# Two mixture-of-experts layers, attention and quantised layers on one core: one slot list of 72 tiles replaced by two lists of 39

## The chip, the cores and the metric

The kernel runs on one core of a Trainium2 chip. The metric is the device time of one execution in microseconds (us), the median of the runs. TensorE (PE) does matrix products, VectorE (DVE) and ScalarE (ACT) elementwise work, GpSimd (POOL) elementwise work and the indirect transfers, and SyncE (SP) issues the plain transfers.

## The reference

The input is 4 x 1024 rows of 128 numbers, 4096 tokens. Two halves of three layers follow each other. In short:

```python
x = x + 0.5 * moe(norm(x)); x = x + attention0(norm(x)); x = x + 0.5 * moe(norm(x))
x = x + 0.5 * fp4_ffn(norm(x)); x = x + attention1(norm(x)); x = x + 0.5 * fp4_ffn(norm(x))

def moe(x):                      # same weights both times
    shared = sum of 2 dense experts   ffn_i(x)
    logits = x @ router_w.T + expert_bias
    rw, sel = top_k(logits, 2); rw = softmax(rw)
    return sum over the 2 chosen of rw_k * ffn_sel_k(x) + shared
# ffn(x) = (silu(x @ w1.T) * (x @ w3.T)) @ w2.T, hidden size 256, 8 routed experts
# fp4_ffn quantises x, the weights and the hidden row in blocks of 16 to a grid of 4 bits, hidden size 352
```

attention0 is causal with 16 heads of 8 over 1024 rows; attention1 has 16 heads of 64.

## The kernel before, in words

X stays in on-chip memory as 32 tiles of 128 tokens (NT = 32). The stages run one after the other, with a barrier and the clearing of semaphores (L34 to L38) between them: experts (`moe_stage`, L285, turn 0), attention0 (`attention0_stage`), experts (turn 1), quantised (`fp4_stage`, L852), attention1, quantised.

**Experts.** DVE normalises into XN (L620), PE turns the rows (L459), ACT and DVE split them into a high and a low part, and PE computes the router's logits (L465). Then two things run beside each other. The first is the shared experts: 32 chunks (8 groups of 512 tokens, 4 hidden pieces each). For chunk n PE does `shared_down(n)`, then `shared_gate_up(n + 2)` (L442, L429, L433), ACT the silu (L569), DVE the product `shared_hidden(n)` (L631). After every fourth chunk ACT copies the sum (L574), PE turns it (L448) and DVE adds it to X (`add_back`, L636). The second is the routing, on DVE between those products: the largest logit and the second largest (`largest`, L647), counts by a product with ones and with a triangle (L482, L483, on PE after chunk 0), the running position of each token in a list sorted by expert (L675 to L686), the destination of each token's two copies (`position`, L655), the gates (L689 to L692), and the expert that owns each tile of the list (L695 to L699). A list of 72 tiles of 128 slots holds both choices of all tokens, each expert's part padded to whole tiles. POOL waits for the destinations and the gates, writes the token's number and gate beside its row (`tag`), and sends the rows to DRAM with one indirect transfer for each of 32 tiles (`send`, L396), first choices, then, when these have landed, second choices.

**The loop over pairs of tiles.** SP loads quads of 4 tiles from DRAM into a ring of 4 buffers (L375), each when the results of the quad four earlier have left; nothing is loaded until both sends have landed (L369, L370). PE begins the loop when all 32 shared chunks are done. The order on PE is written by hand (L540): turn_hidden(r), at even r turn_rows(r / 2 + 2), gate_up(r + 2), down(r). DVE does keep_hidden(r) (L721), at even r low, hidden(r + 2) (L715). ACT scales each result by its gate and POOL scatters it to DRAM in token order (L415). After the last tile SP loads both results of every token back (L381, 4 parts of 2 transfers of 512 KB), and DVE adds the two (L736), adds the sum to X (L744) and measures for the next norm (L67).

**attention0.** DVE sets three buffers (L1778 to L1780), aggregates the statistics (L80) and takes the deviation from ACT (L1687), which has copied the weights before (L1685). Eight groups of rows w follow: PE turns (L1447) and projects the values of the group before (`project_values`, 12 products of 128 columns, L1457); ACT and DVE split. In the first maximum phase PE makes 36 score blocks of 128x512 (L1470) and DVE reduces each (L1732); the main loop begins behind it.

**Quantised.** 16 pairs of tiles. DVE quantises the inner rows of pair n and the hidden rows of pair n - 2 in one go (L782 to L791), POOL multiplies by the scale (L929, then L932), PE turns x (L992) and the hidden rows (L1010), does gate and up products (L1000) and the down products (L1018). The order on PE in one step (L1022) is turn_x(k + 1), turn_h(k - 1), gate_up(k + 1), down(k - 1); on ACT keep_x, keep_h, silu, normalise (L965).

Of the kernel before, what the change touches and what calls it, by code (L numbers as in the profile page):

```python
# [4 lines left out]
F32 = mybir.dt.float32  # L5
# [64 lines left out]
def emit_norm_statistics(nc, C, dve, act_sem, rstd_sem, step_sem, steps, mv, std, rstd, tmp, measured=False):  # L70
# [14 lines left out]
    nc.vector.tensor_scalar(tmp[:, 0:NT], mvv[:, :, 1], EPS, None, ALU.add).then_inc(rstd_sem, 1)  # L85
    dve.wait_ge(act_sem, 1)
# [179 lines left out]
SLOT_TILES = 72  # L266
SLOTS = SLOT_TILES * P
ROW = D + 2
QUADS = SLOT_TILES // QT
# [5 lines left out]
class MoeWeights:  # L275


    def __init__(self, nc, C, s):
        self.nc, self.d = nc, C["dram"]
        self.wh, self.wl = (s.sb(n, [P, E_ALL * GU], F32R) for n in ("wh", "wl"))  # L280
        self.w2 = s.sb("w2", [P, E_ALL * HC * D])
        self.rw, self.rb = s.sb("rw", [P, E_ROUTED]), s.sb("rb", [P, E_ROUTED])


def moe_stage(nc, C, name, Wt, turn):  # L285
# [15 lines left out]
    landed = lambda u, n: 16 * QT * (turn * uses(u) + n)  # L301
    NCHUNK = E_SHARED * HC
    ND = NW * NCHUNK
    with Scope(nc, name) as s:
        XN = s.sb("XN", [P, NT, ROW])
        before, slot_ids = s.sb("before", [P, P]), s.sb("slot_ids", [1, SLOT_TILES])
# [6 lines left out]
        one1, one2, cnt = s.sb("one1", [P, NT, 8]), s.sb("one2", [P, NT, 8]), s.sb("cnt", [P, NT, 8])  # L313
# [3 lines left out]
        below, owner = s.sb("below", [1, SLOT_TILES, 8]), s.sb("owner", [1, SLOT_TILES])  # L317
# [30 lines left out]
        back = [s.sem(f"back{u}") for u in range(PARTS)]  # L348
        added = s.sem("added")
# [5 lines left out]
        with nc.Block() as block:  # L355
            @block.sync
            def _(sp):
# [10 lines left out]
                sp.dma_start(xs_dram, d["c_pad"]).then_inc(padded, 16)  # L368
                sp.wait_ge(sent1, SENT)  # L369
                sp.wait_ge(sent2, SENT)  # L370
                for q in range(QUADS):
                    if q >= RING:

                        sp.wait_ge(y_sent[q % RING], landed(q % RING, q // RING))
                    sp.dma_start(xq[q % RING][:, :, :], xs_dram[q * W:(q + 1) * W, :].rearrange("(j p) c -> p j c", p=P)).then_inc(xq_loaded[q % RING], 16)  # L375
                for u in range(RING):
                    sp.wait_ge(y_sent[u], landed(u, uses(u)))
                for part in range(PARTS):
                    c = slice(part * NT * D // PARTS, (part + 1) * NT * D // PARTS)
                    for k in range(2):  # L380
                        sp.dma_start(YB[k][:, c], y_dram[k * TOKENS:(k + 1) * TOKENS, :].rearrange("(p t) c -> p (t c)", p=P)[:, c]).then_inc(back[part], 16)  # L381

            @block.gpsimd
            def _(pool):
                g_ = nc.gpsimd
                I32 = mybir.dt.int32

                def tag(k, gates):
# [1589 lines left out]
```

## Time and profile before

| what | value |
|---|---|
| median of 3 runs | 2267.09 us |
| lowest and highest run | 2263.54, 2269.77 us |
| the profiled execution's own time | 2251.47 us |
| its span, first to last instruction | 2249.7 us |
| mean granted TensorE clock | 0.897 of full speed |
| PE / DVE / ACT / POOL busy | 76 / 59 / 38 / 35 % of the span |

The times in the rows below are us from the start of the span. The profiled execution is 1.8 us longer than its span, and 0.7% below the median of the other runs. The share of an engine is an average over stages that differ; a stage has to be read on its own.

### The profile page before, as it was taken

To read this page: it belongs to the slowest core of one execution; us is meant where nothing else is said; L and a number is where in the kernel's file an instruction comes from. 1 tells how busy PE (TensorE), PEld (TensorE's weight loads), DVE (VectorE), ACT (ScalarE), POOL (GpSimd) and SP (SyncE) were. 2 spreads that over 40 slices of the span, in tenths; PEclk is the share of its full clock that TensorE was granted. 3 is DMA by queue.
4 is the path that set the end of the run, shared out by engine and by line. 5 is a ranking of instruction groups with operands and counts; after the bars stand their busy time and mean duration, and the time that the engine had idled before them with its cause. 6 is when DMAs were issued, how large, how long until landed. Compare 5 with 4: busy or idle time off the path is not lost. (4 is left out here: it accounts for less than half of the span.)

```text
span 2249.7 us, 30819 instructions
## 1 busy us (share of the span) xinstructions
PE 1715.5 (76%) x10482; PEld 1193.2 (53%) x10529; DVE 1316.4 (59%) x2471; ACT 855.7 (38%) x1319; POOL 787.6 (35%) x775
## 2 busy tenths in 40 slices
PE   3639882898989898899846398806758999999475
PEld 3416772544444444444444167704535888888354
DVE  5403445666666666666353034458978666664696
ACT  2203441355555555555521034403322444444232
POOL 2550551444335334433125505502321333334132
PEclk9859995799999999999958599958968999999798
DMA  5110222000000000000041102220010000000000
GB/s 200 36 60 5 75 68 93 1 1 1 1 1 1 1 1 1 1 1 1 1 160 38 57 5 74 68 91 0 0 39 1 2 0 0 0 0 1 1 0 38
DMA packets 36309, 63.14 MB, mean 28 GB/s; under 512 B 7556, under 2 KB 27972, under 8 KB 35140
## 3 DMA queue, kind: packets, MB, share of 16 engines
q1 hardware_dynamic: 27492, 43.70, 5.8%
q0 software_dynamic: 8704, 17.97, 2.4%
q8 instruction: 66, 1.08, 0.2%
q14 instruction: 47, 0.39, 0.1%
HBM read 41.60 MB, written 29.64 MB: 32 GB/s over the span
## 5 line engine op out<-in xcount | busy, mean ns | idle before, releaser
L1732 DVE TENSOR_REDUCE z_parts<-z_pM 128x4 f32<-128x512 f32 x576 | 377.9, 687 | 220.1 <-PE z_pM L1470 159.9
L1649 ACT ACTIVATE z_Pr<-z_pE 128x1024 f32<-128x1024 f32 (+3 forms) x384 | 305.7, 812 | 248.6 <-PE z_pE L1497 246.3
L1470 PE MATMUL z_pM<-z_K,z_Q 128*128 128x512 f32 x576 | 238.4, 453 | 16.0 <-DVE z_parts L1732 7.3
L1838 POOL TENSOR_SCALAR z_K<-z_K,k_headmask 128x512 fp32r<-128x512 f32 x124 | 191.7, 1566 | 126.0 <-DVE z_K L1722 126.0
L1497 PE MATMUL z_pE<-z_Q,z_K 128*128 128x512 f32 (+3 forms) x768 | 231.5, 384 | 0.9 <-ACT z_Pr L1649 0.6
L1329 POOL TENSOR_TENSOR a_pm<-a_Pn,k_mask 128x512 f32<-128x512 f32 x128 | 132.4, 1058 | 271.6 <-PE a_pT L1167 153.4
L415 POOL DMA_INDIRECT slot_results<-m_yq,m_xq x144 | 138.2, 960 | 239.2 <-ACT m_yq L597 207.4
L1497 PEld LDWEIGHTS z_pE<-z_Q,z_K 128*128 128x128 f32 x768 | 129.9, 189 | 135.2 <-issue 91.3
L1845 POOL TENSOR_SCALAR_AFFINE_SELECT z_Pr<-z_Pr 128x512 f32<-128x512 f32 x128 | 81.6, 637 | 326.9 <-ACT z_Pr L1649 326.9
L1510 PE MATMUL z_pO<-z_Pr,z_V 128*9 128x512 f32 (+3 forms) x1536 | 159.7, 488 | 9.6 <-ACT z_oT L1635 9.3
L442 PE MATMUL m_po<-m_h,s_w 128*128 128x512 f32 x128 | 75.2, 672 | 116.3 <-DVE m_h L631 56.8
L631 DVE TENSOR_TENSOR m_h<-m_sg,m_gu 128x512 f32<-128x512 f32 x64 | 43.9, 687 | 201.5 <-remote 98.5
L1470 PEld LDWEIGHTS z_pM<-z_K,z_Q 128*128 128x128 f32 x576 | 108.6, 193 | 81.0 <-DVE z_parts L1732 67.3
L396 POOL DMA_INDIRECT slot_rows<-m_XN,m_dest x128 | 123.5, 965 | 39.7 <-issue 38.4
L1260 DVE TENSOR_SCALAR a_kz<-a_pk,s_bqk 64x512 f32<-64x512 f32 x128 | 95.9, 749 | 44.3 <-PE a_pk L1149 41.8
L569 ACT ACTIVATE m_sg<-m_gu 128x512 f32<-128x512 f32 x64 | 38.2, 598 | 206.4 <-remote 110.4
L715 DVE TENSOR_TENSOR m_h<-m_sg,m_gu 128x512 f32<-128x512 f32 x72 | 49.5, 688 | 107.8 <-ACT m_sg L589 90.5
L1240 ACT ACTIVATE a_ab<-a_pA 128x512 f32<-128x512 f32 x64 | 38.3, 599 | 147.9 <-PE a_pA L1211 147.9
L442 PEld LDWEIGHTS m_po<-m_h,s_w 128*128 128x128 f32 x128 | 24.0, 208 | 128.0 <-DVE m_h L631 63.8
L589 ACT ACTIVATE m_sg<-m_gu 128x512 f32<-128x512 f32 x72 | 43.0, 598 | 108.5 <-PE m_gu L507 106.1
L1235 ACT ACTIVATE a_pt<-a_pT 128x1024 f32<-128x1024 f32 x64 | 65.6, 1025 | 45.6 <-PE a_pT L1167 45.6
L507 PE MATMUL m_gu<-s_wh,m_xqh 128*128 x144 | 65.3, 454 | 23.0 <-issue 21.8
(281 smaller groups left out, 3771.5 us busy)
## 6 DMA issues: line engine op xcount, KB each, us to landing
slot_rows<-in_c_pad SPq DMA_DIRECT2D x2, 4680.0 KB, 22.9
m_xq<-slot_rows SPq DMA_DIRECT2D x36, 260.0 KB
m_raw<-in_gu SPq DMA_DIRECT2D x2, 2048.0 KB, 8.7
m_XN<-slot_results SPq DMA_DIRECT2D x8, 512.0 KB, 6.7
m_raw<-slot_results SPq DMA_DIRECT2D x8, 512.0 KB, 7.4
slot_results<-m_yq,m_xq POOLq DMA_INDIRECT x144
k_X<-in_x SPq DMA_DIRECT2D x1, 2048.0 KB, 7.4
s_w<-in_w SPq DMA_DIRECT2D x2, 1024.0 KB, 9.9
```

The lines of the kernel that those rows point to most:

```text
L396: g_.indirect_dma_start(xs_dram, bass.IndirectOffsetOnAxis(dest[:, k, t:t + 1], 0), XN[:, t, :], None).then_inc(sent, 16)
L415: g_.indirect_dma_start(y_dram, bass.IndirectOffsetOnAxis(xq[q % RING][:, j % QT, D:D + 1].bitcast(I32), 0), yq[q % RING][:, j % QT, :], N ...
L442: mm(po[:, :], w2[:, o:o + D], h[n % 2][:, :], start=(i == 0), stop=(i == NCHUNK - 1)).then_inc(h_used, 1)
L1260: v.tensor_scalar(kz[r % 2][o, par, :], pk[o, :], Wt["bqk"][o, CH1 + r:CH1 + r + 1], None, ALU.add).then_inc(k_kept, 1)
L1329: g.tensor_tensor(pm[rr % 2][:, :, gg, :, :].rearrange("p h t b -> p h t b"), src.rearrange("p (h t) -> p h t", t=SEQ1).unsqueeze(3).to_br ...
L1470: last = mm(pM[n % 2][:, :].rearrange("p (h k) -> p h k", h=4), Q[G % RING][:, qt * P:(qt + 1) * P], K[G % RING][:, :, kb * P:(kb + 1) * P ...
L1497: last = mm(pE[e % 2][:, h - h0, lo:512], K[G % RING][:, h, kt * P:(kt + 1) * P], Q[G % RING][:, half * 512 + lo:half * 512 + 512], start= ...
L1510: last = mm(pO[32 * h:32 * h + DH0 + 1, lo:512], V[:, (G // 4) * KT + kt, 4 * (G % 4) + h, :], Pr[j % 4][:, h, lo:512], start=(kt == 0), s ...
L1649: a.activation(Pr[j % 4][:, h0:h0 + 2, lo:512], pE[e % 2][:, :, lo:512], ACT.Exp, scale=DH0 ** -0.5).then_inc(exp_done, 1)
L1732: v.tensor_reduce(parts[:, qt, kb, :], pM[n % 2][:, :].rearrange("p (h k) -> p h k", h=4), AX.X, ALU.max).then_inc(maxed, 1)
L1838: g_.tensor_scalar(K[G % RING][:, h, c], K4[:, c].bitcast(F32), headmask[:, h:h + 1], None, ALU.mult).then_inc(k_masked, 1)
L1845: g_.affine_select(blk, blk, [[0, 4], [1, P]], ALU.is_ge, 0.0, base=0, channel_multiplier=-1).then_inc(selected, 1)
```

## The change

- Two slot lists of 39 tiles, first and second choices: 78 tiles, 39 pairs, 20 quads (the last of two tiles) in place of 72, 36 and 18. The counting, ordering and owner steps are run once for each list. The first list's rows carry gate 1.0 and its results are multiplied by g1 where they are added.
- SP waits for the second send only at quad 9, loads the first list's results back at quad 13, ahead of that quad's load, and DVE adds them tile by tile in eight of the pairs. After the last tile only the second list's results come back.
- attention0: two of the three settings of buffers move from DVE to POOL, the third into the wait for the deviation; ACT does one square root of one column right after the copy of the weights; PE runs 24 idle bf16 products of 512 columns before it turns rows and 2 after each group; the value projections move into the maximum phase.
- Quantised stages: gate and up products before the turn of the hidden rows, and silu before the copy of them.

```diff
-SLOT_TILES = 72
+LIST_TILES = NT + E_ROUTED - 1
+SLOT_TILES = 2 * LIST_TILES
-QUADS = SLOT_TILES // QT
+QUADS = -(-SLOT_TILES // QT)
...
+def keep_busy(nc, C, bank, n):
+    for _ in range(n):
+        nc.tensor.matmul(bank, C["identb"][:, :], C["after_query"][:, :], start=True, stop=True, skip_group_check=True)
...
+    COUNT2, GATES_AT = 6, 6
+        ADD_FIRST = 30
...
                 sp.wait_ge(sent1, SENT)
-                sp.wait_ge(sent2, SENT)
                 for q in range(QUADS):
+                    if q == LIST_TILES // QT:
+                        sp.wait_ge(sent2, SENT)
                     if q >= RING:
                         sp.wait_ge(y_sent[q % RING], landed(q % RING, q // RING))
+                    if q == LIST_TILES // QT + RING:
+                        load_back(0)
...
                 for u in range(RING):
                     sp.wait_ge(y_sent[u], landed(u, uses(u)))
-                for part in range(PARTS):
-                    c = slice(part * NT * D // PARTS, (part + 1) * NT * D // PARTS)
-                    for k in range(2):
-                        sp.dma_start(YB[k][:, c], ...).then_inc(back[part], 16)
+                load_back(1)
...
-                tag(0, g1)
+                g_.tensor_copy(XN[:, :, D:D + 1].bitcast(I32), ids[:, 0, :].unsqueeze(2)).then_inc(tagged, 1)
+                g_.memset(XN[:, :, D + 1:D + 2], 1.0).then_inc(tagged, 1)
...
-                    if n == 0:
-                        pe.wait_ge(counted, 1)
+                    if n in (0, COUNT2):
+                        k = 1 if n else 0
+                        pe.wait_ge(counted, k + 1)
...
-                    if n == 3:
+                    if n == GATES_AT:
                         act.wait_ge(gap_ready, 1)
                         a.activation(ex[:, :], dif[:, :], ACT.Exp).then_inc(exp_ready, 1)
...
+                largest(L, m1, one1, 0)
+                shared_hidden(0)
...
+                shared_hidden(1)
+                order(0, 2)
                 shared_hidden(3)
                 position(one1, p1, 0)
+                owners(0, 4)
+                largest(L2, m2, one2, 1)
+                shared_hidden(5)
+                v.tensor_tensor(dif[:, :], m2[:, :], m1[:, :], ALU.subtract).then_inc(gap_ready, 1)
+                shared_hidden(6)
+                order(1, 7)
+                add_back(0)
+                shared_hidden(8)
+                position(one2, p2, 1)
...
+                shared_hidden(9)
+                owners(1, 10)
+                add_back(1)
+                for n in range(11, ND):
...
                     if r + 2 < PAIRS:
                         hidden(r + 2)
+                    if ADD_FIRST <= r < ADD_FIRST + NT // QT:
+                        i = r - ADD_FIRST
+                        dve.wait_ge(back[0][i * QT * PARTS // NT], 16)
+                        for t in range(i * QT, (i + 1) * QT):
+                            c = slice(t * D, (t + 1) * D)
+                            v.scalar_tensor_tensor(X[:, c], YB[0][:, c], g1[:, t:t + 1], X[:, c], ALU.mult, ALU.add).then_inc(first_added, 1)
+                dve.wait_ge(first_added, NT)
                 for part in range(PARTS + 1):
                     if part < PARTS:
-                        dve.wait_ge(back[part], 32)
-                        v.tensor_tensor(YB[0][:, c], YB[0][:, c], YB[1][:, c], ALU.add).then_inc(added, 1)
+                        dve.wait_ge(back[1][part], 16)
+                        v.tensor_tensor(X[:, c], X[:, c], YB[1][:, c], ALU.add).then_inc(added, 1)
...
-                    if part < PARTS:
-                        dve.wait_ge(added, 2 * part + 1)
-                        v.tensor_tensor(X[:, c], X[:, c], YB[0][:, c], ALU.add).then_inc(added, 1)
...
 # fp4_stage, ACT and PE
                     if gated:
                         keep_x(k + 1)
+                        silu(k + 1)
                     if down:
                         keep_h(k - 1)
-                    if gated:
-                        silu(k + 1)
...
                     if gated:
                         turn_x(k + 1)
+                        gate_up(k + 1)
                     if down_too:
                         turn_h(k - 1)
-                    if gated:
-                        gate_up(k + 1)
-                    if down_too:
                         down(k - 1)
...
 # attention0_stage, PE
                 pe.wait_ge(ready, 3)
+                keep_busy(nc, C, pM[1][:, :], 24)
                 pe.wait_ge(w_low, 1)
-                turn_rows(0)
-                for w in range(1, NW):
+                for w in range(NW):
                     turn_rows(w)
-                    project_values(w - 1)
+                    keep_busy(nc, C, pM[1][:, :], 2)
...
-                project_values(NW - 1)
...
                     max_unit(0, n)
+                    if n % 4 == 1 and n // 4 < NW:
+                        project_values(n // 4)
...
 # attention0_stage, ACT, DVE and POOL
                 a.activation(wh[:, :], raw, ACT.Copy).then_inc(w_high, 1)
+                a.activation(rec[:, 0:1], ident[:, 0:1], ACT.Sqrt)
...
-                v.memset(parts[:, :, :, :], -BIG).then_inc(ready, 1)
-                v.memset(pO[:, :], 0.0).then_inc(ready, 1)
-                v.memset(mw[:, :, :, :].bitcast(F32), 0.0).then_inc(ready, 1)
+                emit_norm_statistics(..., measured=True,
+                                     meanwhile=lambda: v.memset(pO[:, :], 0.0).then_inc(ready, 1))
...
+                g_.memset(parts[:, :, :, :], -BIG).then_inc(ready, 1)
+                g_.memset(mw[:, :, :, :].bitcast(F32), 0.0).then_inc(ready, 1)
```

## Rows read from the trace of the kernel before

**Rows 1.** The page's first part: busy time, share and instructions of each engine.

```profile
PE 1715.5 (76%) x10482; PEld 1193.2 (53%) x10529; DVE 1316.4 (59%) x2471; ACT 855.7 (38%) x1319; POOL 787.6 (35%) x775
```

**Rows 2.** Windows: stretch, us, busy PE, PEld, DVE, ACT, POOL, clock, DMA, GB/s.

```profile
100.00:136.00 36.00, 8.42 (x20) 4.97 (x18) 0.69 (x1) 1.79 (x3) 26.24 (x29) 0.59 0.16 51
...
158.00:200.00 42.00, 39.28 (x142) 26.24 (x143) 14.70 (x22) 11.85 (x20) 0.00 (x0) 0.93 0.10 26
...
220.00:280.00 60.00, 53.14 (x335) 44.60 (x334) 28.72 (x43) 25.27 (x59) 32.27 (x35) 1.00 0.26 73
```

**Rows 3.** Timeline of DVE, shared experts (start, length, idle before and releaser).

```profile
81.30 0.69 DVE L631 TENSOR_TENSOR m_h<-m_sg,m_gu 128x512 f32<-128x512 f32 x1 [1.55 <-issue]
83.54 0.69 DVE L631 TENSOR_TENSOR m_h<-m_sg,m_gu 128x512 f32<-128x512 f32 x1 [1.55 <-PE m_gu L433]
...
117.43 0.69 DVE L631 TENSOR_TENSOR m_h<-m_sg,m_gu 128x512 f32<-128x512 f32 x1 [18.29 <-remote]
...
159.49 0.69 DVE L631 TENSOR_TENSOR m_h<-m_sg,m_gu 128x512 f32<-128x512 f32 x1 [21.72 <-remote]
```

**Rows 4.** Timeline of POOL: the first send, the second's first, the last.

```profile
73.43 1.23 POOL L396 DMA_INDIRECT slot_rows<-m_XN,m_dest  x1 [0.69 <-POOL m_XN L391]
...
116.15 0.98 POOL L396 DMA_INDIRECT slot_rows<-m_XN,m_dest  x1 [0.31 <-issue]
...
155.38 0.96 POOL L396 DMA_INDIRECT slot_rows<-m_XN,m_dest  x1 [0.30 <-issue]
```

**Rows 5.** Line 715 in each turn's loop: count, shortest/median/longest ns, first and last start.

```profile
L715 DVE TENSOR_TENSOR m_h<-m_sg,m_gu x36: 686/687/689, 212.5 to 332.7; 128x512 f32<-128x512 f32 x36
...
L715 DVE TENSOR_TENSOR m_h<-m_sg,m_gu x36: 686/689/690, 1337.6 to 1459.0; 128x512 f32<-128x512 f32 x36
```

**Rows 6.** Timeline of all engines in the loop, an odd pair and the next turn.

```profile
295.85 0.36 SPq L375 DMA_DIRECT2D m_xq<-slot_rows  x1
...
296.43 0.69 DVE L721 COPY m_hT<-m_pm 128x512 f32<-128x512 f32 x1
...
297.40 1.10 PEld L527 LDWEIGHTS m_tp<-s_w,m_hT 128*128 128x128 f32 x8
...
298.96 0.60 PE L494 MATMUL m_tp<-k_ident,m_xq 128*128 128x128 f32 x4
```

**Rows 7.** Timeline of the end of the first experts stage.

```profile
344.27 0.33 SPq L381 DMA_DIRECT2D m_XN<-slot_results  x1
...
349.32 1.23 DVE L736 TENSOR_TENSOR m_XN<-m_XN,m_raw 128x1024 f32<-128x1024 f32 x1 [12.22 <-DMA m_raw<-slot_results]
...
352.00 1.23 DVE L736 TENSOR_TENSOR m_XN<-m_XN,m_raw 128x1024 f32<-128x1024 f32 x1 [0.18 <-DMA m_raw<-slot_results]
...
363.56 1.65 DVE L67 BATCH_NORM_STATS2 k_stats<-k_X 128x6 f32<-128x128 f32 x8
```

**Rows 8.** Timeline of the beginning of attention0.

```profile
372.64 1.16 ACT L1685 ACTIVATE s_wh<-z_Pr 128x1152 fp32r<-128x1152 f32 x1 [31.96 <-DMA z_Pr<-in_qkv_w]
...
373.82 1.28 ACT L1687 ACT_TABLE_LOAD   x1
...
377.73 2.18 PE L1447 MATMUL z_pE<-k_ident,z_Pr 128*128 128x128 f32 x8 [39.33 <-DVE z_Pr L1789]
```

**Rows 9.** Windows: attention0's eight groups, columns as in the second group.

```profile
377.00:404.00 27.00, 24.69 (x129) 23.04 (x130) 15.41 (x43) 11.24 (x19) 3.15 (x2) 0.63 0.00 1
```

**Rows 10.** Timeline of the first maximum phase: first reduction, first product of the main loop.

```profile
408.14 1.28 DVE L1732 TENSOR_REDUCE z_parts<-z_pM 128x4 f32<-128x512 f32 x2
...
442.91 1.39 PE L1497 MATMUL z_pE<-z_Q,z_K 128*128 128x512 f32 x2
```

**Rows 11.** Timeline of two steps of the first quantised stage.

```profile
1626.38 0.76 ACT L957 ACTIVATE f_sg<-f_gp 128x704 f32<-128x704 f32 x1 [1.47 <-PE f_upp L1000]
...
1628.22 0.88 DVE L897 TENSOR_TENSOR f_src<-f_sg,f_upp 128x704 f32<-128x704 f32 x1
...
1635.48 0.88 DVE L897 TENSOR_TENSOR f_src<-f_sg,f_upp 128x704 f32<-128x704 f32 x1
```

More of the change, by code:

```diff
@@ L300, in moe_stage @@
     uses = lambda u: len(range(u, QUADS, RING))
-    landed = lambda u, n: 16 * QT * (turn * uses(u) + n)
+    tiles_of = lambda q: min(QT, SLOT_TILES - q * QT)
+    held = lambda u: sum(tiles_of(q) for q in range(u, QUADS, RING))
+    landed = lambda u, n: 16 * (turn * held(u) + min(QT * n, held(u)))
     NCHUNK = E_SHARED * HC
     ND = NW * NCHUNK
+    COUNT2, GATES_AT = 6, 6
     with Scope(nc, name) as s:
         XN = s.sb("XN", [P, NT, ROW])
-        before, slot_ids = s.sb("before", [P, P]), s.sb("slot_ids", [1, SLOT_TILES])
+        before, slot_ids = s.sb("before", [P, P]), s.sb("slot_ids", [1, LIST_TILES])
         ids, restart = s.sb("ids", [P, 2, NT]), s.sb("restart", [P, E_ROUTED * NT])
@@ L347, in moe_stage @@
         PARTS = 4
-        back = [s.sem(f"back{u}") for u in range(PARTS)]
-        added = s.sem("added")
+        back = [[s.sem(f"back{k}{u}") for u in range(PARTS)] for k in range(2)]
+        first_added, added = s.sem("first_added"), s.sem("added")
+        ADD_FIRST = 30
         YB = [XN[:, :, :].rearrange("p t c -> p (t c)")[:, 0:NT * D], raw[:, 0:NT * D]]
@@ L492, in turn_rows @@
                     need(pe, q_low, q)
-                    for j in range(QT):
+                    for j in range(tiles_of(q)):
                         last = nc.tensor.transpose(tp[0][:, j * P:(j + 1) * P], xq[q % RING][:, j, 0:D], ident[:, :])
@@ L645, in _, with largest @@
                 rankv = rank[:, :].unsqueeze(1).to_broadcast([P, NT, 8])
-                def largest(src, m, one):
+                def largest(src, m, one, k):
                     st.done(v.tensor_reduce(m[:, :], src[:, :, :], AX.X, ALU.max))
@@ L684, in _ @@
-                st.count(v.tensor_tensor(base[:, :], cum[:, :], tiles[:, :], ALU.subtract))
-                st.done(v.tensor_tensor(pos[:, :, :], pos[:, :, :], pm[:, NT * 8:2 * NT * 8].rearrange("p (t e) -> p e t", e=8), ALU.add))
-                st.done(v.tensor_tensor(pos[:, :, :], pos[:, :, :], base[:, :].unsqueeze(2).to_broadcast([P, 8, NT]), ALU.add))
+                order(0, 2)
                 shared_hidden(3)
                 position(one1, p1, 0)
+                owners(0, 4)
+                largest(L2, m2, one2, 1)
@@ L692, in _ @@
                 v.tensor_tensor(g2[:, :], g1[:, :], ex[:, :], ALU.mult).then_inc(gates_ready, 2)
-                shared_hidden(4)
-                position(one2, p2, 1)
-                st.done(v.tensor_tensor(below[:, :, :], cum[0:1, :].unsqueeze(1).to_broadcast([1, SLOT_TILES, 8]),
-                                        slot_ids[:, :].unsqueeze(2).to_broadcast([1, SLOT_TILES, 8]), ALU.is_le))
-                st.done(v.tensor_reduce(owner[:, :], below[:, :, :], AX.X, ALU.add))
-                shared_hidden(5)
-                v.tensor_scalar(own[:, :], owner[:, :], float(E_ROUTED - 1), None, ALU.min).then_inc(owners_ready, 1)
-                for n in range(6, ND):
+                shared_hidden(9)
+                owners(1, 10)
+                add_back(1)
+                for n in range(11, ND):
                     shared_hidden(n)
@@ L1688, in _ @@
                 act.wait_ge(ready, 3)
-                high_rows(0)
-                for w in range(1, NW):
+                for w in range(NW):
                     high_rows(w)
-                    keep_values(w - 1)
                     if w in (4, 5):
```

91 lines of the change are left out of this document (54 added, 37 removed).

## The prediction

> **What bounds the kernel now.** I read the page's first part, then windows over the stages, then timelines. TensorE is busy for 76% [rows 1], an average that hides three very different stretches of an experts stage [rows 2]. In the loop over pairs PE is busy 53.1 of 60 us and DVE 28.7: PE sets the pace. Behind the sends, from 158 to 200, PE runs the shared chunks nearly without a gap. Between them, from 100 to 136, PE, DVE and ACT all stand nearly idle while POOL is busy for 26.2 of 36 us. That stretch is the strangest thing in the profile. Products of the shared experts come 2.24 us apart at first; but the tenth starts at 83.54, and the fifteenth only at 159.49, where 76 us would have held 34 [rows 3]. It lies inside the stream of POOL's 64 indirect transfers, one each 1.27 us from 73.4 to 156.3 with one break of a few us between the lists [rows 4], begins some 10 to 12 transfers into it and ends with it. In the loop the same kind of transfer leaves nearly as often, yet PE stays at 53.1 of 60. So I read: an unbroken stream of sends nearly stops the shared experts. Both turns show it.
>
> The end of an experts stage is bound by transfers and DVE together: from the first load back at 344.27 to the last measurement at 365.2, 20.9 us [rows 7]. The start of attention0 waits for the weights, then for a table load on ACT, then runs at a granted clock of 0.63, mostly its lower level of 1.2 GHz [rows 8, 9]. A quantised step is bound by DVE: 7.26 us from product to product, with silu done at 1627.14 and the product at 1628.22, so 1.08 us of slack [rows 11].
>
> **The change, part by part.** Costs are for both turns where two are named.
>
> *Three more pairs.* 35 intervals of the loop take 120.2 us in the first turn and 121.4 in the second, 3.43 and 3.47 a pair [rows 5]. Nothing hides a pair, since PE sets the pace. Three pairs each: 10.3 + 10.4 = **+20.7**. The half quad at the end saves two turns of a tile at most, below 1 us.
>
> *The end of the stage.* Four transfers in place of eight, and one addition in place of two for each part. DVE had an addition of 1.23 us each [rows 7]; four fewer are 4.9 us. The first part needs one transfer, not two, issued some 0.4 us apart; I take 0.7 us for its earlier landing. Parts came 2.7 us apart (349.32, 352.00) with two transfers each, so with one about 1.35, faster than the 1.2 + 1.6 us that DVE then needs. So -5.6 a turn, **-11.3**. Bounds -4.9 and -7 a turn.
>
> *The first list's load back at quad 13.* Four transfers of 512 KB now stand ahead of the load of quad 13 on SP's queue. That load has no slack: a quad is issued at 295.85 and its first turn starts at 298.96, 3.1 us later, with nothing buffered [rows 6]; the quad's own wait for its buffer makes it late by design. Two MB at the rate above (1 MB in 2.7 us) are 5.4 us, and the four issues add over 1 us. PE's order is fixed: behind turn_rows(13) stand gate_up(24) and down(22), which do not need quad 13, and they wait too. I take +6 a turn, **+12**. Bounds: 0, if the rings interleave, and +10, if the clock falls to its lower level in the gap, too. What would hide it is a queue other than SP's; there is none.
>
> *DVE's additions in the loop.* 32 of 128x128, four in each of eight pairs. The nearest rows are 128x128 measurements at 0.2 us apiece (eight in 1.65) and the 128x512 product at 0.69 [rows 7, 3]; I take 0.25, so 1.0 us a pair. They stand behind hidden(r + 2) and ahead of keep_hidden(r + 1). In an odd pair the copy ends at 297.12 and the down product starts at 297.40 [rows 6]: 0.28 us of cover, so 0.75 are lost in four pairs. Even pairs have a turn of rows in the way and more cover. +3 a turn, **+6**. Bounds 0 and 8 x 1.0.
>
> *Routing and shared experts.* The first send no longer waits for g1: perhaps 2 us earlier. That by itself gives nothing back, since the sends end some 56 us before the loop's first product at 212.5 [rows 5], and the slow stretch only moves. Added are some twelve small DVE instructions of up to half a product's elements (0.35 us each, about 4), and a wait of DVE for the second count, which PE makes behind gate_up(8), about 2.5: together three products of 2.24 us fewer when the slow stretch begins, and they have to be made behind it. Second destinations would be ready near 95, long before POOL wants them at 116.15 [rows 4]. 6.7 - 2 gives 4 to 5; I take +4 a turn, **+8**. Bounds -2 and +9 a turn. SP's earlier loads of quads 0 to 3 gain nothing, since PE makes all 32 chunks first. The other counts and memsets are hidden by POOL's waits.
>
> *attention0.* Memsets off DVE and the early square root gain nothing: ACT copies the weights until 373.80, as soon as they land, and the table load of 1.28 us follows that copy in either kernel [rows 8]. PE's 24 idle products of 512 columns are, by estimate, 427 ns each at 1.2 GHz and half of that at 2.4; from about 372.8 they end near 380, 2 us behind the 377.73 at which rows could be turned [rows 8]. In return the eight groups lose 96 value products from their chain, and then DVE's four normalisations and one split, 1.8 us a group, set the pace where the groups took over 3 us each [rows 9]: -10. The value products move into the maximum phase, 34.8 us long before, in which DVE is busy for 36 reductions of 0.64 us, 23 us [rows 10]; 1.35 us of PE for each of eight groups at full clock delays DVE a little, or twice that at the lower clock: +4. Sum with the 2 lost: about -4 at a low clock, and -8 to -10 if the idle products keep it high. I take **-8**. Bounds -16 and +3.
>
> Here a rule bears. The profile gives the stage a clock of 0.63 though PE is busy 24.7 of 27 us [rows 9], and the clock falls in pauses. By the Trainium skill, "TensorE: Matmul & The Clock Gate", "What's actually happening", the lower state is the default and activity releases it, which would carry the full clock past the groups; by it alone the term would be nearer -16 and the sum 8 us less.
>
> *Quantised stages.* Silu comes earlier by the 1.4 us of turn and wait that gate_up passes, but DVE's product has slack already [rows 11]; only the last steps and those at the lower clock gain. Against it, PE now has nothing between turn_h and down while ACT copies. **-3** in both stages. Bounds -9 and +6.
>
> **Sum:** 20.7 - 11.3 + 12 + 6 + 8 - 8 - 3 = +24.4. Against the profiled execution's 2251.5 that is 2275.9; it stands 15.6 us under the median of the runs, 2267.1, on which the same sum gives **2291.5**. About 0.3%, 6.8 us, is what a measurement here can tell from no change.
>
> **Rivals.** *The loop hides its new work.* Rings interleave the load back and the additions find cover, and the shared experts lose nothing: 24.4 - 12 - 6 - 8 = -1.6, 2265.5; with the clock gain of attention0 in full, 2257.5. For it: DVE is busy below half of the loop. Against it: 3.1 us of slack with none to spare, and PE's fixed order. Chance 0.22, somewhat over a third of it (0.08) below the bound of faster.
>
> *The slow stretch shrinks* (the other side). If what stops the shared experts is not the stream of sends but how both sends are waited for, the second list's half, 42 us, is freed, since SP now waits for sent2 only at quad 9. It held about two products where 19 fit, so 36 us a turn would go: 24.4 - 72 = -48, 2219. It decides at the start of the second send, 116.15: a product each 2.24 us behind it. For it: the loop sends nearly as often and is not slowed. Against it: there too SP waits for landings, and the onset comes within the first list. Beside this stands the Trainium skill, "SBUF — State Buffer", "Who interferes with whom": PE and ACT never wait on anyone, and a DMA never contends with a compute engine. By that rule the sends cannot be the cause, which speaks for this rival; the idle of 18 to 22 us ahead of DVE's products speaks against it. With partial forms, chance 0.12.
>
> *The change's two lists have no early part at all:* the loads of list one are early but unused, as costed above; no chance of its own.
>
> **How the numbers follow.** The forecast, slower, has 0.66; its own range is 2277 to 2306, from terms that are off by some 14 us together. The range 2248 to 2308 takes in the first rival with its clock gain and the upper bounds, and leaves the second rival out. Faster: 0.12 + 0.08 = 0.20. Within 0.3%: 0.14 of the first rival and 0.01 of the forecast, 0.15. Slower: 0.65.
>
> **What would show it.** 39 pairs at 3.43 to 3.5 us; a gap of about 6 us on PE before turn_rows(13), with the load's landing as its releaser; in eight pairs near the end 3.8 us rather than 3.45 on average; about 15 us from the last load back to the last measurement; the shared experts' slow stretch with the same two ends, and the loop starting some 4 us later. If PE shows no gap at quad 13, the largest doubtful term is gone. If products come each 2.24 us beside the second send, the forecast is wrong altogether.

## The result and the profile after

Ten runs of the changed kernel have a median of 2280.88 us (2271.65 to 2292.86), ten runs of the kernel before, on the same chip, 2262.69 us (2255.90 to 2269.77). The ratio is 1.0079, with a 95% interval of 1.0058 to 1.0100: slower by 18 us, forecast +24.4. The profiled execution has a span of 2275.4 us against 2249.7.

Stage by stage, between the two profiled executions (+25.7 us in all):

| stretch | first turn | second turn |
|---|---|---|
| start of the experts stage to the loop's first product | +3.4 | +0.6 |
| loop, first product to last | 120.3 to 142.0, +21.8 | 121.4 to 146.8, +25.4 |
| last product to last measurement | -6.8 | -7.4 |
| attention0, from DVE's first instruction | -8.0 | |
| quantised stages | -1.1 | -2.4 |
| attention1 | -0.4 | |

The rows sum to +25.1; the rest lies between the stages. The two quantised stages stand in the columns in their order.

The shares of the engines say nothing of this; PE stands at 76% as in [rows 1]:

```profile
PE 1737.4 (76%) x10647; PEld 1202.1 (53%) x10697; DVE 1338.6 (59%) x2565; ACT 863.2 (38%) x1342; POOL 799.3 (35%) x789
```

**The slow stretch is where it was.** The windows that answer to [rows 2], same columns:

```profile
100.00:136.00 36.00, 9.27 (x16) 4.98 (x16) 2.15 (x4) 0.60 (x1) 26.26 (x29) 0.50 0.26 80
158.00:200.00 42.00, 40.38 (x147) 27.09 (x146) 14.01 (x21) 12.54 (x21) 0.00 (x0) 0.95 0.00 0
220.00:280.00 60.00, 52.82 (x338) 45.24 (x337) 28.81 (x43) 25.39 (x59) 31.59 (x33) 1.00 0.26 72
```

The shared experts' products on DVE (L631 is now L656), as [rows 3], and POOL's sends (L396 is now L414), as [rows 4]:

```profile
101.02 0.69 DVE L656 TENSOR_TENSOR m_h<-m_sg,m_gu 128x512 f32<-128x512 f32 x1 [8.55 <-remote]
...
128.27 0.69 DVE L656 TENSOR_TENSOR m_h<-m_sg,m_gu 128x512 f32<-128x512 f32 x1 [16.92 <-remote]
...
150.69 0.69 DVE L656 TENSOR_TENSOR m_h<-m_sg,m_gu 128x512 f32<-128x512 f32 x1 [21.74 <-remote]
```

```profile
73.14 1.19 POOL L414 DMA_INDIRECT slot_rows<-m_XN,m_dest  x1 [37.55 <-DVE m_dest L703]
...
115.99 0.98 POOL L414 DMA_INDIRECT slot_rows<-m_XN,m_dest  x1 [0.32 <-issue]
...
155.13 0.96 POOL L414 DMA_INDIRECT slot_rows<-m_XN,m_dest  x1 [0.30 <-issue]
```

SP no longer waits for the second send before it loads, and products come 20 us apart as before. One such chunk, the twelfth, inside the stretch, all engines but POOL ("remote" means that the wait ended with a signal, but that the profile finds no instruction that ended shortly before and could have sent it):

```profile
93.06 0.40 PE L453 MATMUL m_gu<-s_xh,s_wl 128*128 128x512 f32 x1
...
93.75 0.40 PE L457 MATMUL m_gu<-s_xh,s_wl 128*128 128x512 f32 x1
...
105.77 0.63 PE L457 MATMUL m_gu<-s_xh,s_wl 128*128 128x512 f32 x1
...
121.88 0.60 ACT L594 ACTIVATE m_sg<-m_gu 128x512 f32<-128x512 f32 x1 [26.77 <-remote]
...
129.01 1.22 PE L466 MATMUL m_po<-m_h,s_w 128*128 128x512 f32 x1 [22.61 <-DVE m_h L656]
```

The reader is to see an order. PE runs two chunks ahead, so the chunk has to be counted: the twelfth gate product ends at 93.5 and the twelfth up product at 94.2 (the one that ends at 106.4 is the thirteenth's). ACT, idle for 26.8 us, starts on the twelfth gate only at 121.9, and DVE on the up product only at 128.3; PE waits for DVE. From 106.4 to 121.9 PE and ACT do nothing and DVE makes one addition of 0.69 us, at 110.65. What comes late is the news that TensorE is done, by 28 and 34 us, and for the thirteenth up product, which DVE takes at 150.69, by 44. The ends of products are modelled, but not to tens of microseconds. In the other direction nothing is late: DVE's product ends at 128.96 and PE starts at 129.01. The kernel before has the same up products late by 10 to 34 us from the twelfth to the sixteenth.

**The loop has one hole.** Its products (L715 is now L756), as [rows 5], and quad 13 (SP's load back is L390, the quad's load L402):

```profile
L756 DVE TENSOR_TENSOR m_h<-m_sg,m_gu x78: 686/687/690, 215.9 to 1495.7; 128x512 f32<-128x512 f32 x78
```

```profile
292.21 1.76 SPq L390 DMA_DIRECT2D m_XN<-slot_results  x4
...
294.01 8.41 SPq L402 DMA_DIRECT2D m_xq<-slot_rows  x2
...
302.36 1.11 PE L519 MATMUL m_tp<-k_ident,m_xq 128*128 128x128 f32 x4 [7.02 <-DMA m_xq<-slot_rows]
...
304.50 0.63 PE L532 MATMUL m_gu<-s_wh,m_xql 128*128 x1
```

Issued at 294.01, the quad is turned at 302.36: 8.4 us where [rows 6] has 3.1. PE idles for 7.0 us, and comes back with products of 0.63 us where 0.39 is usual in the loop, the lower level of the clock (1.2 GHz). The windows give a granted clock of 0.50 from 303.0 to 306.6 and of 0.98 from 309 to 312. Two products of L756 are 12.8 us apart here and 15.7 in the second turn, where the neighbours at that place take 4.5: +8.3 and +11.2. In the second turn the quad is issued at 1429.57, 2.8 us behind the first load back, and turned at 1439.45; PE idles for 9.5 us.

**The end of the stage**, as [rows 7] (the addition L736 is gone, L785 adds to X):

```profile
368.35 1.76 SPq L390 DMA_DIRECT2D m_raw<-slot_results  x4
...
372.72 2.42 DVE L785 TENSOR_TENSOR k_X<-k_X,m_raw 128x1024 f32<-128x1024 f32 x2 [10.00 <-DMA m_raw<-slot_results]
...
380.42 3.19 DVE L67 BATCH_NORM_STATS2 k_stats<-k_X 128x6 f32<-128x128 f32 x16
```

From the first load to the end of the measurements 15.3 us in place of 20.9.

**attention0**, as [rows 8] (timeline) and [rows 9] (windows):

```profile
391.37 6.66 PE L293 MATMUL z_pM<-k_after_query,k_identb 128*128 128x512 bf16 x23 [27.36 <-DVE z_pO L1828]
...
397.86 0.60 PE L1490 MATMUL z_pE<-k_ident,z_Pr 128*128 128x128 f32 x4
```

```profile
391.00:395.00 4.00, 3.63 (x10) 1.50 (x12) 0.73 (x2) 2.77 (x4) 2.35 (x1) 0.57 0.05 14
395.00:415.00 20.00, 15.53 (x81) 9.20 (x79) 16.19 (x47) 7.73 (x13) 3.40 (x3) 1.00 0.01 1
415.00:450.00 35.00, 30.00 (x138) 22.61 (x139) 25.70 (x38) 8.65 (x14) 20.50 (x9) 0.80 0.00 0
```

The idle products run at half clock at first, then the groups have a granted clock of 1.00. From DVE's first instruction to the first maximum's reduction 27.3 us pass rather than 38.9, and from there to the end of the stage 3.6 us more. The settings of buffers, 1.9 us ahead of the aggregation before, have left DVE, but the norms begin 8.1 us behind DVE's first instruction where it was 8.0: the gain lies behind them, from the first norm to the first reduction, 19.2 us in place of 30.9.

**Quantised**, as [rows 11]:

```profile
1647.37 0.76 ACT L1003 ACTIVATE f_sg<-f_gp 128x704 f32<-128x704 f32 x1 [2.72 <-PE f_upp L1045]
...
1649.98 0.88 DVE L943 TENSOR_TENSOR f_src<-f_sg,f_upp 128x704 f32<-128x704 f32 x1
...
1657.24 0.88 DVE L943 TENSOR_TENSOR f_src<-f_sg,f_upp 128x704 f32<-128x704 f32 x1
```

Silu is done 1.85 us ahead of the product instead of 1.08, and the step is 7.26 us as before.

### The profile page after: what moved, and what is told of

It is laid out like the page before. It is cut to its first block and busy times, and to the rows that moved or that the text cites. A ratio compares the mean times of both kernels' runs of the same rounds, so it can differ in the third digit from the quotient of the medians.

```text
span 2275.4 us, 31453 instructions
## 1 busy us (share of the span) xinstructions
PE 1737.4 (76%) x10647; PEld 1202.1 (53%) x10697; DVE 1338.6 (59%) x2565; ACT 863.2 (38%) x1342; POOL 799.3 (35%) x789
## 5 line engine op out<-in xcount | busy, mean ns | idle before, releaser
L439 POOL DMA_INDIRECT slot_results<-m_yq,m_xq x156 | 149.5, 958 | 278.9 <-ACT m_yq L622 249.4
L414 POOL DMA_INDIRECT slot_rows<-m_XN,m_dest x128 | 124.0, 969 | 112.2 <-DVE m_dest L703 73.8
L656 DVE TENSOR_TENSOR m_h<-m_sg,m_gu 128x512 f32<-128x512 f32 x64 | 44.0, 687 | 179.9 <-remote 120.0
L756 DVE TENSOR_TENSOR m_h<-m_sg,m_gu 128x512 f32<-128x512 f32 x78 | 53.6, 688 | 108.2 <-ACT m_sg L614 87.5
L532 PE MATMUL m_gu<-s_wh,m_xqh 128*128 x156 | 72.0, 462 | 20.7 <-issue 19.6
```

The lines of the kernel that those rows point to most:

```text
L414: g_.indirect_dma_start(xs_dram, bass.IndirectOffsetOnAxis(dest[:, k, t:t + 1], 0), XN[:, t, :], None).then_inc(sent, 16)
L439: g_.indirect_dma_start(y_dram, bass.IndirectOffsetOnAxis(xq[q % RING][:, j % QT, D:D + 1].bitcast(I32), 0), yq[q % RING][:, j % QT, :], N ...
```

## The experiments

Four parts of the theory were in dispute: the hole at quad 13, the additions, the price of lists and of the rest apart, and above all what stops the shared experts. Each ratio is against runs of the kernel before on the same chip, whose median was 2260.5 to 2265.9 in all of them.

**The lists alone.** The changed kernel with `fp4_stage` and `attention0_stage` of before.

> The kernel after with attention0 and the quantised stages as before: the two lists alone. Theory (the two traces of the whole change read by stage: +3.4, +21.8, -6.8 in the first experts stage, +0.6, +25.4, -7.4 in the second): +37 us against the kernel before, with 39 pairs and a gap of about 8 to 11 us on PE at quad 13. Rival (the two profiled executions differ by chance of the chip and the lists cost only their three pairs less the shorter end): +9 us.

2289.58 us (4 runs), ratio 1.0111 (1.0074 to 1.0148), +24 us, between the two expectations. Slower by more than the whole change, but by less than the sum of the lists' terms (+35). Its loops take 141.2 and 148.0 us with the same hole (12.2 and 13.6 us at quad 13), and its attention0 762.7 us, as before.

**The rest alone.** The kernel before with attention0 and the quantised stages of the changed one.

> The kernel before with only the changes of attention0 and of the quantised stages. Theory: -8.0 in attention0, -1.1 and -2.4 in the quantised stages as between the two traces, so -11.5 us. Rival (attention0's gain hangs on what clock the stage begins with, which the new experts stage changed): between -4 and -7.

2240.45 us (5 runs), ratio 0.9901 (0.9871 to 0.9931), -25 us, twice what was expected. Its profile shows attention0 at 756.4 us from DVE's first instruction to the next stage's against 764.6 (762.7 of them from the aggregation on), and the quantised stages 2.8 and 3.0 shorter: 14 us. The other eleven are not in the stages that were changed. Its span is 12.8 us under the first profile of the kernel before and 25.9 under the second (below).

**The load back behind quad 13's load.**

```diff
-                    if q == LIST_TILES // QT + RING:
-                        load_back(0)
                     sp.dma_start(xq[q % RING]..., rows_of...)
+                    if q == LIST_TILES // QT + RING:
+                        load_back(0)
```

> The kernel after with load_back(0) issued behind the load of quad 13 in place of ahead of it. Theory (the gap is queueing on SP's ring behind 2 MB): quad 13 is turned 3 us after its issue again, quad 14 is issued later than its buffer is free but with cover for part of it, so both gaps of 8.3 and 11.2 us shrink to under 3 us each, 13 to 19 us less than the kernel after. Rival (the 2 MB slow every transfer of the loop, whatever their place in the queue): the gap moves to quad 14 and the time falls by less than 5 us.

2272.60 us (10 runs), ratio 1.0036 (1.0016 to 1.0055): 8 to 10 us less than the changed kernel, between the two expectations in time, though the gap moved to quad 14 as the rival said. The timeline of SP's issues and of the turns tells why:

```profile
294.33 1.93 SPq L390 DMA_DIRECT2D m_XN<-slot_results  x4
...
297.51 0.60 PE L519 MATMUL m_tp<-k_ident,m_xq 128*128 128x128 f32 x4
...
305.24 3.46 SPq L400 DMA_DIRECT2D m_xq<-slot_rows  x2
...
308.12 1.12 PE L519 MATMUL m_tp<-k_ident,m_xq 128*128 128x128 f32 x4 [4.03 <-DMA m_xq<-slot_rows]
```

Quad 13 is turned on time (297.51), but PE then waits 4.0 us for quad 14. The products there are 9.9 us apart in the first turn, and 6.2 with 5.3 behind it in the second. The hole moved one quad and shrank; it did not go.

**The load back one part behind each of quads 13 to 16.**

```diff
+                    part = q - LIST_TILES // QT - RING
+                    if 0 <= part < PARTS:
+                        load_back(0, [part])
```

> The changed kernel with the first list's load back cut in four: one part of 512 KB behind the load of each of quads 13 to 16, in place of four parts ahead of quad 13. Theory (2 MB in a row on SP's queue are what makes a quad late; half a MB fits into the 3.1 us between a quad's issue and its turn, or nearly): no interval of the loop over 7 us, loops of 132 to 134 us in both turns where the changed kernel's took 142.0 and 146.8, so 2280.9 - 19 = about 2262. Rival (each part still delays the next quad by its whole 1.35 us and its issue, four times): intervals of 6 us at four quads, about 8 to 9 us less than the changed kernel in all, as with the whole load one quad later.

2261.40 us (10 runs), ratio 1.0004 (0.9986 to 1.0023). The loops take 134.4 and 132.6 us, and no interval is over 5.7 us. Timeline of the same place:

```profile
300.46 0.36 SPq L400 DMA_DIRECT2D m_xq<-slot_rows  x1
...
300.86 0.51 SPq L390 DMA_DIRECT2D m_XN<-slot_results  x1
...
303.58 0.66 PE L520 MATMUL m_tp<-k_ident,m_xq 128*128 128x128 f32 x4
```

The theory holds, with its number: by the two ratios, 2 MB in a row ahead of a load that has no slack cost the changed kernel 17 us, all of its loss.

**The additions behind the loop.**

```diff
-                    if ADD_FIRST <= r < ADD_FIRST + NT // QT:
-                        ... four additions of 128x128 ...
+                for i in range(NT // QT):
+                    ... the same four additions, after the loop ...
                 dve.wait_ge(first_added, NT)
```

> The kernel after with the 32 additions of the first list all behind the loop, ahead of the second list's. Theory of the prediction (they cost 0.75 us in four odd pairs): the loop shortens by 3 us a turn, and the additions fit into DVE's idle time before the last load lands, so 6 us less. Rival (they found cover in the loop, as the unchanged pair times from pair 30 on say): within 2 us of the kernel after.

2285.86 us (4 runs), ratio 1.0106 (1.0059 to 1.0152), against 1.0079 of the changed kernel: nothing gained, and the theory's 6 us less did not come. From pair 30 on the last eight intervals sum to 26.9 and 25.8 us without the additions and 27.8 and 28.2 with them, so they cost 0.9 and 2.4 us; and at the end they cost 5.4 us a turn. They belong in the loop.

**The kernel before, profiled again.**

> The kernel before, unchanged, profiled once more: the profiled execution shown first took 2251.5 us while the runs of the same kernel have a median of 2265.9. If its stages differ by more than 2 us anywhere (attention0 above all, whose clock was 0.63 in the beginning), that is where runs of this kernel vary, and the idle products take that variation away; if the profile is again near 2251, profiled runs of this kernel are shorter than the others and stage differences against it understate what the runs show.

2264.54 us, span 2262.8, 13.1 us more than the first profile of the same code. Its loops take 124.3 and 126.3 us where the first had 120.3 and 121.4, the way to the loops is 2.6 us longer, the first quantised stage 2.8; attention0 is 0.7 shorter. In the loops it is single intervals (7.5, 8.3 and 6.2 us where 4.5 to 5.3 is usual), at other places each time. So executions of one kernel scatter by 5 us a loop, the first profile was a lucky one, and a difference of 3 us in a loop or in the way to it, from two profiles, proves nothing. attention0 scatters less: 760.2 to 763.6 us from its aggregation in six profiles with its old form, 756.4 to 757.6 in seven with the new one.

**Pauses between the sends.** A fill of a tile that nobody reads, and a wait for it, behind every send; otherwise the kernel before.

```diff
+        idle = s.sb("idle", [P, 384])          # 128, 4 in the others
                     for t in range(NT):
                         g_.indirect_dma_start(xs_dram, ...).then_inc(sent, 16)
+                        g_.memset(idle[:, :], 0.0).then_inc(paused, 1)
+                        pool.wait_ge(paused, k * NT + t + 1)
```

> The kernel before, with a fill of 128x384 on POOL and a wait for it behind every send, so one send each 1.9 us rather than 1.27; the sends then end near 198 rather than at 156. Theory (an unbroken stream of one indirect transfer per 1.27 us is what holds back TensorE's completions, and at the loop's mean rate of one per 1.72 us it does not): the shared products keep coming each 2.24 us through the stream, all 32 are done by about 150, and the loop's first product follows the last send at about 205 rather than 212.5: 7 us a turn less, ratio 0.993. Rival (it is each send that costs TensorE some time, or the sends being under way at all): the slow stretch lasts as long as the sends, to 198, and the loop begins near 250, about 75 us slower in all, ratio 1.033.

> The same with a fill of 128x128, about 0.3 us: one send each 1.57 us, sends end near 177. Theory, if the threshold lies above 1.57 us: the slow stretch stays, a little milder, and the time is within 15 us of the kernel before; if it lies below: shared products each 2.24 us, first product of the loop near 185, about 50 us faster in all, ratio 0.977. Rival: the slow stretch lasts to 177 and the loop begins near 232, about 40 us slower.

> The kernel before with a fill of 128x4 and a wait behind every send: a send each 1.33 to 1.37 us rather than 1.27 (1.45 with a fill of 128x128). Theory (a threshold of the rate between 1.27 and 1.45): the slow stretch is there, perhaps milder, later or shorter, time between 2195 and 2260. Rival (another instruction between two indirect transfers is what matters, whatever the rate): no slow stretch, sends end near 162, first product of the loop near 174, 14 us less than with the fill of 128x128: about 2174.

| fill | a send each | last send | last shared product | loop's first product | time | ratio |
|---|---|---|---|---|---|---|
| none | 1.27 us | 155.4 | 200.9 | 212.5 | 2262.7 | 1 |
| 128x4 | 1.36 | 160.2 | 186.5 | 198.1 | 2223.7 | 0.9834 (0.9802 to 0.9866) |
| 128x128 | 1.46 | 168.0 | 136.2 | 181.2 | 2187.4 | 0.9691 (0.9656 to 0.9726) |
| 128x384 | 1.67 | 180.4 | 135.5 | 193.7 | 2216.7 | 0.9806 (0.9780 to 0.9831) |

A fill of 0.22 us on an engine that was the only busy one, and the kernel is 3.1% faster. With the fill of 128x128, POOL's and DVE's timelines:

```profile
75.84 0.96 POOL L397 DMA_INDIRECT slot_rows<-m_XN,m_dest  x1 [0.28 <-POOL m_idle L398]
76.80 0.22 POOL L398 MEMSET m_idle<- 128x128 f32 x1
77.30 0.96 POOL L397 DMA_INDIRECT slot_rows<-m_XN,m_dest  x1 [0.28 <-issue]
```

```profile
100.82 0.69 DVE L634 TENSOR_TENSOR m_h<-m_sg,m_gu 128x512 f32<-128x512 f32 x1 [1.57 <-issue]
...
103.06 0.69 DVE L634 TENSOR_TENSOR m_h<-m_sg,m_gu 128x512 f32<-128x512 f32 x1 [1.55 <-issue]
```

and the window of [rows 2]'s first line: PE, idle there for 28 of 36 us before, never stops.

```profile
100.00:136.00 36.00, 36.00 (x141) 24.61 (x140) 12.73 (x19) 11.88 (x20) 28.00 (x51) 1.00 0.13 43
```

With the fill of 128x4 the stretch is milder (DVE's timeline; DVE idle for 4 to 13 us where it was 20, and in between for 2 to 4):

```profile
106.06 0.69 DVE L634 TENSOR_TENSOR m_h<-m_sg,m_gu 128x512 f32<-128x512 f32 x1 [7.21 <-remote]
...
120.25 0.69 DVE L634 TENSOR_TENSOR m_h<-m_sg,m_gu 128x512 f32<-128x512 f32 x1 [8.58 <-remote]
...
123.12 0.69 DVE L634 TENSOR_TENSOR m_h<-m_sg,m_gu 128x512 f32<-128x512 f32 x1 [2.19 <-PE m_po L445]
```

Three things follow. The stream of sends is the cause, since only the pauses in it were added. It is its pace and not the lack of another instruction between two sends, since the same fill and wait with 4 columns only soften it. The step lies between 1.36 and 1.46 us a send in this kernel; beyond it, a longer pause only makes the sends end later (my expectation of 1.9 us for 384 columns was too high, and the loop came 11 us earlier than expected for it). The fill's tile also shifts the place of other tiles in on-chip memory; that was not varied by itself. What the sends and TensorE's completions share was not tried and stays open.

By the Trainium skill, "SBUF — State Buffer", "Who interferes with whom", PE and ACT wait for nobody and a DMA does not contend with a compute engine. The section is on access to on-chip memory, and so far the trace agrees: the products themselves are not stretched (0.63 us at the lower clock in the stretch shown above). But the signals behind them come up to 44 us late, so the rule does not clear the sends, and the measurement decides.

**The changed kernel, paced** with the same fill of 128x128, and then with the load back spread as well.

> The changed kernel with the same fill of 128x128 and wait behind every send. The shared experts are then done near 137 in either kernel, and what the early load of the first list is worth is seen for the first time. Theory: PE begins the loop near 150, turns quads 0 to 3, and stalls at quad 4 (about 164) until POOL, which first has to finish the second send (168), has scattered quad 0 and SP has loaded quad 4, near 179; so the loop ends about where the paced kernel before ends it (301), then the end of the stage is 7 us a turn shorter, attention0 and the quantised stages give their 8 to 12, and the quad 13 gap costs 8 to 11 a turn: about 2187 - 14 - 10 - 2 x 1 + 19 = 2180, level with the paced kernel before. Rival (the early start gives its 31 us a turn in full, since results wait in the ring without a stall): about 2120. A third, that the whole difference of the change is unaffected by the pace: 2187 + 18 = 2205.

> The same with the first list's load back one part behind each of quads 13 to 16. By the theory the gap at quad 13 goes and the rest stays: 19 us less than with the whole load ahead of quad 13, about 2160; by the rival of the run above about 2100. If the two differ by less than 10 us, the spread load meets a busier queue in this schedule.

2170.22 us (4 runs), ratio 0.9596 (0.9559 to 0.9634), and 2152.69 us (4 runs), ratio 0.9524 (0.9491 to 0.9558). Only now does the early load matter. The shared experts are done at 141.2, and the loop's first product comes at 152.7, 28.5 us earlier than in the paced kernel before, while POOL is still sending the second list. Turns and SP's load of quad 4 in the first of the two:

```profile
163.49 0.60 PE L522 MATMUL m_tp<-k_ident,m_xq 128*128 128x128 f32 x4
...
175.02 7.13 SPq L403 DMA_DIRECT2D m_xq<-slot_rows  x2
...
177.92 0.66 PE L522 MATMUL m_tp<-k_ident,m_xq 128*128 128x128 f32 x4 [0.34 <-DMA m_xq<-slot_rows]
```

Quad 4 waits until POOL has ended the second send and scattered quad 0, as expected (turned at 177.9, forecast near 179), but PE loses only some 10 us around it (6.5 and 10.2 us between products where 3.3 is usual), so the loop ends 2.4 us later than the paced one of before for three pairs more. The loops take 151.2 and 155.5 us, and with the load spread 143.8 and 143.2. Both times fell 7 to 10 us below what the theory gave; the rival's 2120 and 2100 are out. The last is the fastest of all these kernels, 4.8% below the kernel before; against the paced kernel before, the lists and the rest are worth 1.7%.

**The rest without TensorE's idle products.**

> The kernel before with attention0 and the quantised stages of the changed one, but without TensorE's idle products (24 ahead of the first group, 2 behind each). With them, the first aggregation to the first reduction of the first maximum phase took 27.1 us rather than 36.9, at a granted clock of 1.00 rather than 0.61, and the rest of the stage 3.5 us more. Theory (the idle products raise the clock, and that is worth more than half of the 9.8): the groups run at a clock near 0.6, first reduction 31 to 33 us behind the first aggregation, in all 4 to 6 us above the kernel with them, near 2245. Rival (moving the value products off the groups' chain gives it all; the clock follows from less waiting): first reduction 26 to 28 us behind, time 2238 to 2240.

2243.53 us (4 runs), ratio 0.9907 (0.9876 to 0.9938); with them 0.9901. The windows of its groups and of its first maximum phase:

```profile
376.00:402.00 26.00, 10.84 (x41) 7.41 (x42) 19.36 (x81) 9.93 (x16) 7.86 (x6) 0.63 0.09 28
402.00:437.00 35.00, 33.83 (x121) 25.88 (x122) 19.12 (x32) 8.18 (x13) 15.42 (x6) 0.56 0.00 1
```

The rival is right on the groups: they run at 0.63 and are no longer than at 1.00 (26.6 us from the aggregation to the first reduction with the low clock, 27.1 with the high). DVE is the busiest engine there, 19.4 of 26 us, once the value products are gone. What the idle products buy comes in the maximum phase behind, at 0.56 without them and 0.80 with them: the whole stage is 759.2 us without, 756.4 with them, 764.6 before. The 2.8 us rest on one profile without idle products; the runs, 2243.53 and 2240.45 us with intervals that overlap, do not tell the two kernels apart.

## Why the prediction was right, and where its sizes were off

The forecast, slower, came true; 2291.5 was 10.6 us high. 4.4 of that is the basis: the median of three runs, 2267.1, stood over that of ten, 2262.7. The other 6 are in the sum. That the sum came so near is partly luck: in the profiles the load back cost 7.5 us more than its term, and the additions and the routing together 6.7 us less. The range, 2248 to 2308, held the first rival, too, so the number alone says little; what bears the forecast out is the hole at quad 13, where and for the reason that it gave.

| term | predicted | profiles | by experiments |
|---|---|---|---|
| three pairs | +20.7 | | +22.1 |
| end of the stage | -11.3 | -14.2 | |
| load back at quad 13 | +12 | +19.5 | 17 (whole load against spread) |
| additions in the loop | +6 | | +3.3 |
| routing, shared experts | +8 | +4.0 | +10.3 when paced |
| attention0 | -8 | -8.0 | -5.4 without the idle products, -2.8 more with them |
| quantised | -3 | -3.5 | |

*Pairs.* The undisturbed loops, 134.4 and 132.6 us with the spread load, 120.3 and 121.3 in the paced kernel before, differ by 12.7 us a turn; less the additions (3.3 in both turns) that is 22.1 for six pairs, 3.7 each where I took 3.45.

*Load back.* The right mechanism, and even its upper bound: "+10, if the clock falls to its lower level in the gap, too" is what happened (8.3 and 11.2, the second beyond the bound). The term was mis-sized because I took +6 for transfers and issues, which came to 7.1 us in the first turn (1.8 of issues, and a turn 8.4 us behind the quad's issue where it was 3.1) and 9.6 in the second (2.8, and 9.9 for 3.1), and chose as if the clock stood. The waiting instruction also held PE's order back exactly as said.

*Additions.* They take 1.15 us for four, near the 1.0 estimated, and 0.9 and 2.4 us a turn were lost, not 3.

*Routing.* When nothing slows the shared experts, in the paced kernels, they end 5.0 and 5.3 us later than before: rather more than two products of 2.24 us, not three. The first send moved by 0.3 us, not 2, so the 4 to 5 us worked out came near for the paced kernel by two errors that cancel. In the unpaced kernels the first turn shows 3.4 and the second 0.6; where the slow stretch takes up the rest was not traced.

*The end of the stage.* From the first load to the last measurement 15.3 us for 20.9, which is the 5.6 forecast. The other 1.2 us lie ahead of it: from the loop's last product to that load 10.4 us (357.9 to 368.35) where it was 11.6 (332.7 to 344.27). The half quad that I had dismissed as under 1 us may be the reason; nothing here separates it.

*attention0.* The total was right and its parts not. I had -10 for the groups and +2 for the idle products ahead of them, together -8, and measured is -11.7 from the first norm to the first reduction; +4 behind them came as +3.6. That the settings off DVE gain nothing was right (norms 8.1 us in, for 8.0). But I had counted on the clock for half of the term, and the idle products that raise it bring under 3. The windows show a granted clock of 0.63 without idle products and of 1.00 with them. The rule in the Trainium skill, "TensorE: Matmul & The Clock Gate", "What's actually happening", that activity releases the throttle, agrees with that. The 16 us that I had let it give are not there, as the groups take no longer at the low clock.

*The rivals.* "The loop hides its new work" falls with the hole at quad 13; once that is gone (the spread load) the kernel is level with before, 2261.4, near the 2265.5 that it gave. "The slow stretch shrinks" falls outright: the changed kernel loads at 115 and its shared experts still crawl to 163. The cause that I named against it from [rows 3, 4], the unbroken stream, is shown by the pauses; my fault was to treat it as fixed, since it is worth four times the change. The price that I gave this rival was a little low, too: 17 products of 2.24 us are 38 us a turn, not 36.

What stays open: a load back issued from another engine's queue, which the prediction dismissed, was not tried. And the rest of the change alone is worth 25 us by runs and 14 by stages, and within the whole change (against the lists alone) 7 to 9. The scatter of the loops covers part of that; nothing here separates it. The same gap shows once the load is spread: the sum without its term is +12.4 us, and the kernel measures level with before. So some ten microseconds by which the runs are better than the stages say went into the near agreement, too.

## What to carry to other kernels

Where several engines stand idle and a wait is put down to "remote", look for the engine that never pauses, and give it a pause: a test of two lines showed 3% here. An early load is worth nothing while something else holds up its user, so price it again each time such a thing is taken away: with its load back spread, the same change brings nothing in one schedule and 1.7% in the other. And do not put megabytes ahead of a small load with no slack on the same queue: cut into pieces behind one small load each, they cost nothing here that could be seen.

## What the runs showed of the hardware that was not expected

- During back-to-back indirect transfers from POOL at one per 1.27 us, TensorE's signals reach DVE up to 34 us (before) and 44 us (changed kernel) behind the end of the product, beginning some ten transfers into the stream and ending with it. At one per 1.36 us they are up to 20 us late; at 1.46 us DVE starts 0.1 us behind the product's end, 0.4 at most.
- One break in the stream (between the two lists, two sends 3.2 us apart) does not cure it; 0.2 us more behind every transfer does.
- Behind four loads of 512 KB a quad was turned 8.4 and 9.9 us after its issue rather than 3.1, and one such load behind each quad cost nothing that can be seen.
- After the 7.0 us of idle at quad 13 TensorE's products took 0.63 us up to 306.8, and 0.39 again from 309.4: the hole costs more than its idle time.
